# Two attention blocks, each with a feed-forward layer: the second norm folded into the feed-forward, the first norm on GpSimd, the rotation's swap by transfer, and another order of work within a step

## The chip, the cores and the metric

The kernel runs on one core of a Trainium2 chip. The metric is the device time of one execution in microseconds (us). Three runs of the kernel before took 1183.99, 1199.1 and 1211.83 us; the median is 1199.1 us. The engines are called PE (TensorE), DVE (VectorE), ACT (ScalarE), POOL (GpSimd) and SP (SyncE, which here only issues transfers).

## The reference

The input x has 32 batch elements of 256 tokens with 128 channels. Four layers follow, each on a normalised x and added to x; the two feed-forward layers use the same weights:

```
x = x + attn_a(layernorm(x))      # 16 heads of 8 channels, rotation (rope) of q and k, softmax, projection, biases
x = x + ffn(layernorm(x))         # x @ (W + up @ (lo_up @ (lo_down @ down))).T + b
x = x + attn_b(layernorm(x))      # no rotation; each of the four products is scaled and biased
x = x + ffn(layernorm(x))
```

layernorm is (x - mean) / sqrt(var + 1e-5) over the 128 channels. Softmax runs over 256 keys for each of 16 heads. All is float32 in the reference.

## The kernel before, in words

A **turn** is one batch element in one attention block with the feed-forward behind it: 64 turns, the first 32 with the rotation (block a), the last 32 without it (block b, which reads what block a stored in `mid`). The program is software pipelined. In **step** c (from -5 to 67) every engine works on several turns at once: PE takes the scores of turn c, the row maxima of turn c+2, the projections of turn c+4, and so on. Each engine's part of a step is written out by hand: 16 head positions h, and small tables (`PE_AT`, `ACT_AT`, `DVE_AT`, `QK_OUT_AT`, `QUADS_AT`) say behind which head the other work of the step stands; `POOL_ORDER` and `SP_ORDER` give the order of jobs in POOL's and SP's part. Waits on counting semaphores (`reach`) keep the engines in step.

The way of a turn t, with the lines of the profile:

- **First norm** (step t-5): DVE takes the statistics of x (bn_stats, L516) and the variance (L523, L526), POOL the power -0.5 (L372), DVE forms `xn` (L583), PE transposes it (L690), ACT copies it out (L446).
- **q and k** (step t-4): PE multiplies (L704). In block a ACT writes `qk_raw` (L429) and, with the two halves of the partitions exchanged, `qk_swap` (L431, four instructions); POOL multiplies by cosine and sine and adds (L396 to L402). In block b ACT writes `qk` and its bfloat16 part (L426, four instructions).
- **Splits** (step t-3): POOL takes the float32 values apart into three bfloat16 parts (L365, L366, L368). SP sends them to DRAM (`parts`, L282) and reads them back laid out head by head (`stacks`, L321 for qs and three DMAs of L325 for ks; 72 rows in all on each side, so that one bfloat16 product with 72 rows carries the float32 score).
- **Maxima** (step t-2): PE forms the scores token-major (L659, behind the landing of the stacks), DVE takes the maximum of each row (L546, 16 a step, out of two PSUM banks). In step t-1 DVE splits the maxima (`mxp`, L552 and L556), PE transposes them (L697), ACT writes `mrow` (L452) and SP sends it into qs as two more rows (L300).
- **Scores** (step t): PE key-major (L647, three PSUM banks), ACT the exponential (L441, 16 a step), PE the product with the values and with ones for the sums (L672, called a quad here: 8 passes of 4 column groups side by side, 8 quads a step).
- **Sums** (step t+1): ACT copies the result out (`o_sb`, L457) and issues two DMAs that fetch the sums (`rs`, L463); DVE takes the reciprocals (L591); SP sends them to DRAM (L330) and reads them back spread over the partitions (`rb`, two DMAs, L334).
- **Second half of a turn** (steps t+2 to t+4): POOL multiplies (`ctxn`, L377), PE projects (y, L719), DVE adds x and bias (`x1`, L599 or L602; POOL had added the bias to x, `xb`, L385), DVE statistics and variance, POOL power (L357), DVE forms `x1n` (L566), PE transposes (L711), ACT copies (L482), PE multiplies with the feed-forward's weights (z, L733), DVE adds `x1b` (L615; POOL had made x1 + bias, L390), SP stores two turns at a time (L311).

SP issues its transfers one behind the other and waits between them, in the order `parts`, `rows` (mrow and a load of x), `stacks`, `sums` (the store), `reciprocals`.

## Time and profile before

| | |
|---|---|
| median of three runs | 1199.1 us (1183.99 to 1211.83) |
| the profiled execution | 1198.67 us |
| its span, first to last instruction | 1196.9 us |
| mean granted TensorE clock | 0.974 |
| busy: PE / DVE / ACT / POOL | 1099.6 / 1025.5 / 820.3 / 638.5 us |
| DMA: moved, mean rate | 148.56 MB, 124 GB/s |

Busy time is the union of an engine's instructions; waits and the issuing of transfers don't count. The profile gives groups of instructions by line with their mean duration, the waits with the instruction that ended them, the chain of work that ended last, and the time line. An idle stretch is put down to what came last before the engine went on. A landing is when the last part of a transfer has reported.

### The profile page before, as it was taken

To read this page: it belongs to the slowest core of one execution; us is meant where nothing else is said; L and a number is where in the kernel's file an instruction comes from. 1 tells how busy PE (TensorE), PEld (TensorE's weight loads), DVE (VectorE), ACT (ScalarE), POOL (GpSimd) and SP (SyncE) were. 2 spreads that over 40 slices of the span, in tenths; PEclk is the share of its full clock that TensorE was granted. 3 is DMA by queue.
4 is the path that set the end of the run, shared out by engine and by line. 5 is a ranking of instruction groups with operands and counts; after the bars stand their busy time and mean duration, and the time that the engine had idled before them with its cause. 6 is when DMAs were issued, how large, how long until landed. Compare 5 with 4: busy or idle time off the path is not lost.

```text
span 1196.9 us, 30607 instructions
## 1 busy us (share of the span) xinstructions
PE 1099.6 (92%) x9866; PEld 628.8 (53%) x9866; DVE 1025.5 (86%) x2248; ACT 820.3 (69%) x1729; POOL 638.5 (53%) x654
## 2 busy tenths in 40 slices
PE   2699999999999999999999999999999999999994
PEld 1254555554555555555555555555555555556453
DVE  2787999997899999999999989999999999998633
...
GB/s 115 122 101 117 136 140 128 126 148 96 130 137 126 130 143 131 118 135 149 122 135 133 136 124 137 139 132 126 131 145 122 125 133 143 124 136 128 92 39 37
DMA packets 141697, 148.56 MB, mean 124 GB/s; under 512 B 23474, under 2 KB 123954, under 8 KB 132274
## 3 DMA queue, kind: packets, MB, share of 16 engines
...
q8 instruction: 40, 0.66, 0.2%
q14 instruction: 31, 0.25, 0.1%
...
## 4 chain that ended last, share of the span: by engine, by line
PE 51%; DVE 21%; DMA 11%; issue 9%; POOL 4%; SPq 2%; ACT 2%; DVEq 1%; ACTq 0%; POOLq 0%
PE ps_mx L659 13%; PE ps_st L647 13%; PE ps_pv L672 12%; DVE mx L546 9%; DVE x1n L566 6%; DMA ks<-parts_dram 5%; PE ps_small L704 4%; PE ps_small L719 4%; DMA parts_dram<-part 3%; DVE xn L583 3%; PE ps_small L733 2%; PE ps_small L725 2%; DMA rsum_dram<-rinv 1%; PE ps_small L697 1%; DVE mxp L556 1%
## 5 line engine op out<-in xcount | busy, mean ns | idle before, releaser
L441 ACT ACTIVATE pt<-ps_st 128x512 f32<-128x512 f32 x1024 | 594.7, 598 | 286.6 <-PE ps_st L647 239.0
L546 DVE TENSOR_REDUCE mx<-ps_mx 128x2 f32<-128x512 f32 x1024 | 688.3, 683 | 113.8 <-PE ps_mx L659 104.4
L659 PE MATMUL ps_mx<-ks,qs 72*128 72x256 bf16 x2048 | 407.9, 282 | 47.4 <-DMA ks<-parts_dram 23.4
L647 PE MATMUL ps_st<-qs,ks 74*128 74x256 bf16 x2048 | 402.4, 279 | 1.3 <-ACT pt L441 1.0
L672 PE MATMUL ps_pv<-pt,vpad 128*32 128x256 f32 x4096 | 331.8, 396 | 0.2
L647 PEld LDWEIGHTS ps_st<-qs,ks 74*128 74x128 bf16 x2048 | 158.4, 98 | 233.5 <-ACT pt L441 138.5
L659 PEld LDWEIGHTS ps_mx<-ks,qs 72*128 72x128 bf16 x2048 | 184.9, 100 | 131.5 <-DVE mx L546 71.8
L357 POOL TENSOR_TENSOR rstd<-ve,half_neg 128x2 f32<-128x2 f32 x64 | 44.8, 700 | 291.9 <-DVE ve L526 291.7
L672 PEld LDWEIGHTS ps_pv<-pt,vpad 128*32 128x32 f32 x4096 | 81.4, 108 | 110.2 <-issue 98.9
L566 DVE TENSOR_SCALAR x1n<-x,mv,rstd 128x128 f32<-128x128 f32 x128 | 121.9, 955 | 4.1 <-POOL rstd L357 4.1
L372 POOL TENSOR_TENSOR rstd<-ve,half_neg 128x2 f32<-128x2 f32 x64 | 44.2, 690 | 121.0 <-DVE ve L526 116.6
L365 POOL TENSOR_TENSOR part<-qk,part 128x512 bf16<-128x512 f32 x64 | 74.0, 1157 | 49.2 <-ACT part L426 46.6
L377 POOL TENSOR_TENSOR ctxn<-o_sb,rb 128x512 f32<-128x512 f32 x64 | 81.5, 1274 | 9.6 <-DMA rb<-rsum_dram 9.6
L583 DVE TENSOR_SCALAR xn<-xa,mv,rstd 128x128 f32<-128x128 f32 x128 | 73.4, 575 | 9.9 <-POOL rstd L372 9.9
L396 POOL TENSOR_TENSOR qk_cos<-qk_raw,pack_second 128x512 f32<-128x512 f32 x32 | 40.7, 1271 | 71.8 <-ACT qk_swap L431 71.8
L368 POOL TENSOR_TENSOR part<-rest,part 128x512 bf16<-128x512 f32 x64 | 74.0, 1157 | 5.0
L366 POOL TENSOR_TENSOR rest<-qk,part 128x512 f32<-128x512 f32 x64 | 73.9, 1155 | 0.0
L719 PE MATMUL ps_small<-pack_second,ctxn 128*128 128x128 f32 x512 | 69.4, 279 | 3.3 <-POOL ctxn L377 3.3
L719 PEld LDWEIGHTS ps_small<-pack_second,ctxn 128*128 128x128 f32 x512 | 63.7, 196 | 4.6 <-issue 3.7
L431 ACT ACTIVATE qk_swap<-ps_small,pack_first 64x256 f32<-64x256 f32 x128 | 53.0, 462 | 1.5
L457 ACT ACTIVATE o_sb<-ps_pv 128x512 f32<-128x512 f32 x64 | 38.2, 597 | 15.9 <-PE ps_pv L672 14.3
L390 POOL TENSOR_TENSOR x1b<-x,pack_rows 128x256 f32<-128x256 f32 x64 | 46.5, 726 | 0.0
...
## 6 DMA issues: line engine op xcount, KB each, us to landing
...
rb<-rsum_dram SPq DMA_DIRECT2D x128, 128.0 KB
xa<-in_x SPq DMA_DIRECT2D x16, 256.0 KB, 3.0
xr<-in_x SPq DMA_DIRECT2D x16, 256.0 KB, 2.9
mid<-x SPq DMA_DIRECT2D x16, 256.0 KB, 7.0
xa<-mid SPq DMA_DIRECT2D x16, 256.0 KB, 3.3
```

The costliest lines, as they stand in the source:

```text
L365: nc.gpsimd.tensor_tensor(part[:, :, 1], now, part[:, :, 0], ALU.subtract)
L366: nc.gpsimd.tensor_tensor(rest[:, :, :], now, part[:, :, 0], ALU.subtract).then_inc(rest_ok, 1)
L368: nc.gpsimd.tensor_tensor(part[:, :, 2], rest[:, :, :], part[:, :, 1], ALU.subtract).then_inc(parts_ok, 1)
L377: nc.gpsimd.tensor_tensor(ctxn[:, :, :], o_sb[:, n.ring(-2, 2)], rb[:, :, :], ALU.mult).then_inc(norm_ok, 1)
L441: nc.scalar.activation(pt[:, u, h % 4], ps_st[:, ST_BANK[h]], ACT.Exp, scale=float(D) ** -0.5).then_inc(exp_ok, 1)
L546: nc.vector.tensor_reduce(mx[:, n.ring(2, 2), :, h], ps_mx[:, h % 2], AX, ALU.max, negate=True).then_inc(mx_ok, 1)
L566: last = nc.vector.tensor_scalar(x1n[:, i], x1[:, i], mv2[:, i, 0:1], rstd2[:, i:i + 1], ALU.subtract, ALU.mult)
L583: last = nc.vector.tensor_scalar(xn[:, i], xa_now[:, i], mv1[:, i, 0:1], rstd1[:, i:i + 1], ALU.subtract, ALU.mult)
L647: last = mm(ps_st[:, ST_BANK[h], s], ks[0:KALL, r, h, s * 128:s * 128 + 128], qs[0:KALL, r, h, :], start=True, stop=True)
L659: last = mm(ps_mx[:, h % 2, i], qs[0:KMAX, r, h, i * 128:i * 128 + 128], ks[0:KMAX, r, h, :], start=True, stop=True)
L672: last = mm(ps_pv[32 * j:32 * j + 32, r], vpad[:, n.ring(off, 2), s, i, r * 4 + j, :], pt[:, u, j, s], start=(i == 0 and s == 0), stop=(i ...
L719: last = mm(bank[:, i * C:i * C + C], ctxn[:, r, i * 128:i * 128 + 128], woP[a][r], start=(r == 0), stop=(r == 1))
```

## The change

- The **second norm is folded into the feed-forward**. The weights are multiplied once, at the start, by the matrix that takes off the mean (`center`); PE transposes `x1` itself (`x1T`), and the factor 1/sqrt(var + eps) is multiplied onto z when `x2` is formed, in two instructions of 128 columns (tokens lie on partitions there). `x1n` is gone.
- The **first norm** `xn` is formed by POOL, right behind its power.
- The **swap of the rotation** is made by two transfers that SP issues (`swaps`): ACT writes only `qk_raw`, two instructions; `qk_swap` is filled from it. In block b ACT writes `qk` only. POOL makes the bfloat16 parts with two copies and two subtractions (before: three subtractions, and in block a a second sum).
- The **projection's bias** is put into a spare row of the projection matrix that meets the softmax sum times its reciprocal; POOL's `xb` is gone, and the scale of block b is multiplied into the matrix. The **sums** are fetched with one DMA (before: two), the reciprocals read back with one (before: two), `v` is written with one ACT instruction (before: two).
- The **order** within a step is new on all engines, some work moves to another step (x1T, z, rstd2 and x1b one step earlier, `parts` one step earlier, q and k and xnT one step earlier), and there is one step less at the end.

```diff
+VSTEP = 2 * (8 * 32 + 2 * D)
 LN_EPS = 1e-5
-FIRST, LAST = -5, TURNS + 3
+FIRST, LAST = -5, TURNS + 2
-PE_AT = {"z": 0, "xnT": 1, "mrow": 3, "q": 5, "k": 5, "x1nT": 9, "y0": 12, "y1": 12, "v": 13}
-ACT_AT = {"xnT": 3, "o_sb": 3, "sums": 4, "mrow": 3, "x1nT": 9, "v": 13}
-DVE_AT = {"var2": 2, "mxp1": 0, "mxp2": 1, "x2": 1, "st1_0": 2, "st1_1": 3, "var1": 4, "x1n_0": 5, "x1n_1": 6,
-          "xn_0": 7, "xn_1": 8, "recip": 10, "x1": 12, "st2_0": 14, "st2_1": 15}
-
-QK_OUT_AT = [{(0, 0): 5, (1, 0): 6, (0, 1): 7, (1, 1): 7, (0, 2): 9, (1, 2): 9},
-             {(0, 0): 6, (1, 0): 7, (0, 1): 8, (1, 1): 9}]
-
-QUADS_AT = {(0, 0): 6, (0, 1): 7, (1, 0): 9, (1, 1): 10, (2, 0): 14, (2, 1): 17, (3, 0): 18, (3, 1): 19}
-POOL_ORDER = ["splits", "rstd2", "rstd1", "norm", "x1b", "xb", "rope"]
-SP_ORDER = ["parts", "rows", "stacks", "sums", "reciprocals"]
+PE_AT = {'mrow': (1, 11), 'v': (1, 4), 'y0': (-2, 6), 'y1': (-2, 8), 'xnT': (5, 5), 'x1T': (-2, 12), 'z':
+         (-2, 14), 'q': (5, 14), 'k': (5, 15)}
+ACT_AT = {'o_sb': (-1, 2), 'mrow': (1, 10), 'sums': (-1, 5), 'v': (1, 3), 'xnT': (5, 7), 'x1T': (-2, 11)}
+DVE_AT = {'mxp1': (1, 0), 'mxp2': (1, 1), 'st1_0': (5, 0), 'st1_1': (5, 0), 'var1': (5, 0), 'x1': (-2, 7),
+          'st2_0': (-2, 10), 'st2_1': (-2, 10), 'recip': (-1, 9), 'var2': (-2, 13), 'x2': (-3, 0)}
+
+QK_OUT_OFF = 4
+QK_OUT_AT = {0: 0, 1: 0}
+
+QUADS_AT = {(0, 0): 9, (0, 1): 9, (1, 0): 12, (1, 1): 16, (2, 0): 17, (2, 1): 18, (3, 0): 18, (3, 1): 18}
+POOL_ORDER = ['xn', 'norm', 'rope', 'splits', 'rstd2', 'x1b']
+SP_ORDER = ['swaps', 'store', 'stacks', 'reciprocals_out', 'rows', 'parts', 'reciprocals_back']
...
+                if job == "store" and n.c % 2 == 0 and n.has(-3):
+
+                    reach_all(sp, n, (x2_out, 8, -4, 0), (x2_ok, 1, -2, 0))
+                    sp.dma_start(pair_of(out if n.second(-3) else mid, n, -4), x2[:, (n.c - 4) // 2 % 2]
+                                 ).then_inc(x2_out, 16)
+                if job == "swaps" and n.has(4) and not n.second(4):
+
+                    reach_all(sp, n, (qk_ok, 1, 5, 0), (rope_ok, 1, 4, 0), (swaps_in, 32, 4, 0))
+                    for to, of in ((slice(0, 64), slice(64, 128)), (slice(64, 128), slice(0, 64))):
+                        sp.dma_start(qk_swap[to], qk_raw[of, n.ring(4, 2)]).then_inc(swaps_in, 16)
...
-                if job == "reciprocals" and n.has(-1):
-
-                    reach_all(sp, n, (rinv_ok, 1, 0, 0), (rb_in, 32, -1, 0))
+                if job == "reciprocals_out" and n.has(-1):
+
+                    reach_all(sp, n, (rinv_ok, 1, 0, 0), (rb_in, 16, -1, 0))
                     sp.dma_start(rsum_dram, rinv[:, :]).then_inc(rinv_out, 16)
+                if job == "parts" and n.has(4):
+
+                    reach_all(sp, n, (parts_ok, 1, 5, 0), stacked(n, 2))
+                    sp.dma_start(parts_dram[n.ring(4, 2)].rearrange("w s p t -> p (w s) t"),
+                                 part[:, n.ring(4, 2)].rearrange("p w s t -> p (w s) t")).then_inc(parts_out, 16)
+                if job == "reciprocals_back" and n.has(-1):
+
                     reach_all(sp, n, (rinv_out, 16, 0, 0), (norm_ok, 1, -1, 0))
-                    back = rsum_dram.rearrange("(i j c) n -> i j (c n)", i=2, j=4)
-                    for i in range(2):
-                        sp.dma_start(rb[i:128:2], back[i].unsqueeze(1).broadcast_to((4, 16, 512))
-                                     ).then_inc(rb_in, 16)
+                    back = rsum_dram.rearrange("(g c) n -> g (c n)", g=8)
+                    sp.dma_start(rb[:, :, :].rearrange("p r t -> p (r t)"),
+                                 back.unsqueeze(1).broadcast_to((8, 2 * D, 2 * T))).then_inc(rb_in, 16)
...
+                if job == "splits" and n.has(4):
+
+                    now, split = qk[:, n.ring(4, 2)], part[:, n.ring(4, 2)]
+                    if n.second(4):
+                        reach(pool, qk_ok, n, 1, 5)
+                    else:
+                        reach(pool, rope_ok, n, 1, 5)
+                    reach(pool, parts_out, n, 16, 3)
+                    pool.sem_inc(pool_gate)
+                    nc.gpsimd.tensor_copy(split[:, :, 0], now).then_inc(part0_ok, 1)
+                    reach(pool, part0_ok, n, 1, 5)
+                    nc.gpsimd.tensor_tensor(rest[:, :, :], now, split[:, :, 0], ALU.subtract).then_inc(rest_ok, 1)
+                    reach(pool, rest_ok, n, 1, 5)
+                    pool.sem_inc(pool_gate)
+                    nc.gpsimd.tensor_copy(split[:, :, 1], rest[:, :, :]).then_inc(part1_ok, 1)
+                    reach(pool, part1_ok, n, 1, 5)
+                    nc.gpsimd.tensor_tensor(split[:, :, 2], rest[:, :, :], split[:, :, 1], ALU.subtract
+                                            ).then_inc(parts_ok, 1)
...
-                if job == "rstd1" and n.has(5):
+                if job == "xn" and n.has(5):
                     reach(pool, ve1_ok, n, 1, 6)
                     nc.gpsimd.tensor_tensor(rstd1[:, :], ve1[:, :], half_neg[:, :], ALU.pow).then_inc(rstd1_ok, 1)
+                    reach(pool, rstd1_ok, n, 1, 6)
+                    reach(pool, xnT_ps, n, 1, 5)
+                    pool.sem_inc(pool_gate)
+                    xa_now = xa[:, (n.c + 5) // 2 % 2, (n.c + 5) % 2]
+                    for i in range(TT):
+                        last = nc.gpsimd.tensor_scalar(xn[:, i], xa_now[:, i], mv1[:, i, 0:1], rstd1[:, i:i + 1],
+                                                       ALU.subtract, ALU.mult)
+                    last.then_inc(xn_ok, 1)
...
+                if job == "x1b" and n.has(-2):
+
+                    reach(pool, x2_ok, n, 1, -2)
+                    reach(pool, x1_ok, n, 1, -1)
                     nc.gpsimd.tensor_tensor(x1b[:, :, :], x1[:, :, :],
                                             bf_rows.unsqueeze(1).broadcast_to((128, TT, C)), ALU.add
                                             ).then_inc(x1b_ok, 1)
                     reach(pool, qk_ok, n, 1, 5)
-                    nc.gpsimd.tensor_tensor(qk_cos[:, :, :], qk_raw[:, :, :], cos_t, ALU.mult)
+                    nc.gpsimd.tensor_tensor(qk_cos[:, :, :], qk_raw[:, n.ring(4, 2)], cos_t, ALU.mult)
+                    reach(pool, swaps_in, n, 32, 5)
                     nc.gpsimd.tensor_tensor(qk_swap[:, :, :], qk_swap[:, :, :], sin_t, ALU.mult).then_inc(rope_a, 1)
                     reach(pool, rope_a, n, 1, 5)
-                    nc.gpsimd.tensor_tensor(qk[:, n.ring(4, 2)], qk_cos[:, :, :], qk_swap[:, :, :], ALU.add)
-
-                    reach(pool, parts_out, n, 16, 4)
-                    nc.gpsimd.tensor_tensor(part[:, :, 0], qk_cos[:, :, :], qk_swap[:, :, :], ALU.add
+                    nc.gpsimd.tensor_tensor(qk[:, n.ring(4, 2)], qk_cos[:, :, :], qk_swap[:, :, :], ALU.add
                                             ).then_inc(rope_ok, 1)
...
+            def qk_out(n, w, off):
+
+                src = small(n, "qk", off)[:, w * T:(w + 1) * T]
+                if n.second(off):
+                    return nc.scalar.activation(qk[:, n.ring(off, 2), w], src, ACT.Identity, scale=scal[:, w:w + 1],
                                                 bias=cols[1][:, w:w + 1])
-                if lot == 0:
-                    return nc.scalar.activation(qk_raw[:, w], src, ACT.Identity, bias=cols[0][:, w:w + 1])
-                to, of = (slice(0, 64), slice(64, 128)) if lot == 1 else (slice(64, 128), slice(0, 64))
-                return nc.scalar.activation(qk_swap[to, w], src[of], ACT.Identity, bias=cols[0][of, w:w + 1])
+                return nc.scalar.activation(qk_raw[:, n.ring(off, 2), w], src, ACT.Identity, bias=cols[0][:, w:w + 1])
...
+                    if due("sums"):
+                        off = ACT_AT["sums"][0]
+                        reach(act, rsum_in, n, 16, off)
+                        reach(act, rinv_ok, n, 1, off)
+                        reach(act, o_ok, n, 1, off + 1)
+                        act.dma_start(rs[:, :], o_sb[D:128:2 * D, n.ring(off, 2)]).then_inc(rsum_in, 16)
+                    for w, at in QK_OUT_AT.items():
...
+                nc.vector.tensor_scalar(center[:, :], ident, -1.0 / C, None, ALU.add)
...
+                for r in range(2):
+                    nc.vector.tensor_scalar(woP[1][r], woP[1][r], scal[:, 3:4], None, ALU.mult).then_inc(setup_dve, 1)
+                dve.wait_ge(setup_dve, 7)
+
+                for a in range(2):
+                    nc.vector.scalar_tensor_tensor(woP[a][0], bo_rows[a], ident[:, D:D + 1], woP[a][0],
+                                                   ALU.mult, ALU.add).then_inc(setup_dve, 1)
+                dve.wait_ge(setup_pe, 5)
+                nc.vector.tensor_copy(wfT, ps_pv[:, 1, 0:128]).then_inc(setup_dve, 1)
...
+                reach(dve, stats_sem, n, 1, off + 1)
+                dve.sem_inc(dve_gate)
...
+                        if due(f"st1_{i}"):
+                            off = DVE_AT[f"st1_{i}"][0]
                             if i == 0:
-                                reach(dve, rstd2_ok, n, 1, -2)
-                                reach(dve, x1nT_ps, n, 1, -3)
-                            last = nc.vector.tensor_scalar(x1n[:, i], x1[:, i], mv2[:, i, 0:1], rstd2[:, i:i + 1],
-                                                           ALU.subtract, ALU.mult)
-                            if i == 1:
+                    if due("var1"):
+                        off = DVE_AT["var1"][0]
+                        reach(dve, xn_ok, n, 1, off)
+                        variance(st1, mv1, ve1, n, off, stats1, aggr1, ve1_ok)
+                    if due("x1"):
+
+                        off = DVE_AT["x1"][0]
+                        reach(dve, y_ps, n, 1, off + 1)
+                        reach(dve, xr_in, n, 8, off + 2 - (n.c + off) % 2)
+                        reach(dve, x1T_ps, n, 1, off)
+                        reach(dve, x1b_ok, n, 1, off)
+                        nc.vector.tensor_tensor(x1[:, :, :], tiles(small(n, "y", off)),
+                                                xr[:, (n.c + off) // 2 % 2, (n.c + off) % 2], ALU.add
+                                                ).then_inc(x1_ok, 1)
...
+                        for i in range(TT):
+                            last = nc.vector.scalar_tensor_tensor(
+                                x2[:, (n.c + off) // 2 % 2, (n.c + off) % 2, i], tiles(small(n, "z", off))[:, i],
+                                rstd2[:, i:i + 1], x1b[:, i], ALU.mult, ALU.add)
+                        last.then_inc(x2_ok, 1)
```

**DVE, from the split of the maxima in a steady step on.** Before:

```order
L552 CAST mxp<-mx 128x2x16
L546 TENSOR_REDUCE mx<-ps_mx 128x2
L556 TENSOR_TENSOR mxp<-mx,mxp 128x2x16
L615 TENSOR_TENSOR x<-ps_small,x1b 128x256
L546 TENSOR_REDUCE mx<-ps_mx 128x2
L523 BN_AGGR mv<-st 128x2 x2
L526 TENSOR_SCALAR ve<-mv 128x2
L516 BN_STATS st<-xa 128x6
L546 TENSOR_REDUCE mx<-ps_mx 128x2
L516 BN_STATS st<-xa 128x6
L546 TENSOR_REDUCE mx<-ps_mx 128x2
L523 BN_AGGR mv<-st 128x2 x2
```

and with the change (`x` is x1 where it is read from xr, x2 where x1b is read):

```order
L577 CAST mxp<-mx 128x2x16
L540 BN_STATS st<-xa 128x6 x2
L549 BN_AGGR mv<-st 128x2 x2
L552 TENSOR_SCALAR ve<-mv 128x2
L629 SCALAR_TENSOR_TENSOR x<-ps_small,rstd,x1b 128x128 x2
L570 TENSOR_REDUCE mx<-ps_mx 128x2
L582 TENSOR_TENSOR mxp<-mx,mxp 128x2x16
L570 TENSOR_REDUCE mx<-ps_mx 128x2 x6
L607 TENSOR_TENSOR x<-ps_small,xr 128x256
L570 TENSOR_REDUCE mx<-ps_mx 128x2 x2
L599 RECIPROCAL rinv<-rs 128x32
```

The statistics, variance and x2 stand together behind the first head of the step instead of being spread over it; xn and x1n, which followed in the four heads after the rows shown of before, are in no place; the reciprocal stands behind the tenth maximum instead of the eleventh.

**SP, one step of block a in which x is stored, with what each transfer waits for.** Before:

```order
L282 DMA parts_dram<-part 128x6x256 [waits stacks_in_even,parts_ok]
L300 DMA qs<-mrow 2x16x256 [waits xr_in,xb_ok,mrow_ok,mrows_in]
L275 DMA xr<-in_x 128x4x128
L321 DMA qs<-parts_dram 72x1x4096 [waits st_ps,parts_out]
L325 DMA ks<-parts_dram 24x1x4096 x3
L311 DMA mid<-x 128x4x128 [waits x2_ok]
L330 DMA rsum_dram<-rinv 128x32 [waits rb_in,rinv_ok]
L334 DMA rb<-rsum_dram 64x1x512 [waits norm_ok,rinv_out]
```

and with the change:

```order
L296 DMA qk_swap<-qk_raw 64x512 [waits swaps_in,rope_ok,qk_ok]
L296 DMA qk_swap<-qk_raw 64x512
L290 DMA mid<-x 128x4x128 [waits x2_ok]
L305 DMA qs<-parts_dram 72x1x4096 [waits st_ps,parts_out]
L309 DMA ks<-parts_dram 24x1x4096 x3
L333 DMA rsum_dram<-rinv 128x32 [waits rb_in,rinv_ok]
L325 DMA qs<-mrow 2x16x256 [waits xa_in,xn_ok,mrow_ok,mrows_in]
L283 DMA xa<-in_x 128x4x128
L337 DMA parts_dram<-part 128x6x256 [waits stacks_in_even,parts_ok]
L343 DMA rb<-rsum_dram 128x1x512 [waits norm_ok,rinv_out]
```

The two swaps and the store now stand ahead of the stacks, the reciprocals go out behind the stacks and come back at the end of the step, and `parts` has moved behind `rows`, for a turn one later.

## Rows read from the trace of the kernel before

**Rows 1.** The page, part 1: span; busy time, share and count by engine.
```profile
span 1196.9 us, 30607 instructions
...
PE 1099.6 (92%) x9866; PEld 628.8 (53%) x9866; DVE 1025.5 (86%) x2248; ACT 820.3 (69%) x1729; POOL 638.5 (53%) x654
```
**Rows 2.** Instructions that touch mxp: duration min/median/max in ns, first and last start.
```profile
L552 DVE CAST mxp<-mx x64: 163/172/1002, 48.7 to 1148.5; 128x32 bf16<-128x32 f32 x64
```
**Rows 3.** Windows: length, busy us (count) of PE, PEld, DVE, ACT, POOL; granted clock, DMA share, GB/s.
```profile
280.00:300.00 20.00, 18.02 (x123) 9.70 (x124) 12.57 (x30) 10.91 (x23) 9.94 (x10) 0.73 0.32 85
400.00:417.50 17.50, 16.56 (x158) 9.59 (x155) 16.45 (x36) 13.00 (x28) 12.40 (x13) 1.00 0.50 143
600.00:617.20 17.20, 16.62 (x159) 9.51 (x155) 15.96 (x36) 12.43 (x26) 7.42 (x9) 1.00 0.49 136
```
**Rows 4.** Groups by line: count, busy us, mean ns, idle before and what ended it.
```profile
L546 DVE TENSOR_REDUCE mx<-ps_mx 128x2 f32<-128x512 f32 x1024 | 688.3, 683 | 113.8 <-PE ps_mx L659 104.4
...
L659 PE MATMUL ps_mx<-ks,qs 72*128 72x256 bf16 x2048 | 407.9, 282 | 47.4 <-DMA ks<-parts_dram 23.4 <-DVE mx L546 14.6
...
L566 DVE TENSOR_SCALAR x1n<-x,mv,rstd 128x128 f32<-128x128 f32 x128 | 121.9, 955 | 4.1 <-POOL rstd L357 4.1
...
L368 POOL TENSOR_TENSOR part<-rest,part 128x512 bf16<-128x512 f32 x64 | 74.0, 1157 | 5.0
...
L583 DVE TENSOR_SCALAR xn<-xa,mv,rstd 128x128 f32<-128x128 f32 x128 | 73.4, 575 | 9.9 <-POOL rstd L372 9.9
...
L390 POOL TENSOR_TENSOR x1b<-x,pack_rows 128x256 f32<-128x256 f32 x64 | 46.5, 726 | 0.0
...
L615 DVE TENSOR_TENSOR x<-ps_small,x1b 128x256 f32<-128x256 f32 x64 | 26.6, 415 | 6.7 <-PE ps_small L733 5.0 <-issue 1.7
```
**Rows 5.** The chain that ended last, from 686 to 728 us, its transfers: start, us, what.
```profile
686.20 6.10 DMA rsum_dram<-rinv
...
693.58 5.82 DMA parts_dram<-part
699.41 0.81 SPq L321
...
701.68 7.92 DMA ks<-parts_dram
709.72 0.39 PE ps_mx L659 x2
```
**Rows 6.** The same chain, pieces of PE further on.
```profile
722.89 0.89 PE ps_small L719 x8
...
725.11 0.22 PE ps_mx L659 x2
725.33 0.57 PE ps_pv L672 x8
725.89 0.32 PE ps_st L647 x2
```
**Rows 7.** Instructions that touch part: from the issue of a transfer of it to its landing.
```profile
DMA to landing us min/median/max: 2.7/4.3/7.2
```
**Rows 8.** The page, part 6: transfers issued, KB each, median us from issue to landing.
```profile
xa<-in_x SPq DMA_DIRECT2D x16, 256.0 KB, 3.0
```
**Rows 9.** Time line, 270 to 302 us: start, us, instruction, idle time before it.
```profile
276.44 1.10 ACTq L463 DMA_DIRECT2D rs<-o_sb  x2
...
286.66 0.35 DVE L591 RECIPROCAL rinv<-rs 128x32 f32<-128x32 f32 x1 [2.83 <-DMA rs<-o_sb]
...
287.62 0.39 PE L659 MATMUL ps_mx<-ks,qs 72*128 72x256 bf16 x2 [1.41 <-DVE mx L546]
```
**Rows 10.** The chain that ended last, from 1168 us to the end.
```profile
1173.90 1.73 DMA rs<-o_sb
...
1178.04 4.92 DMA rb<-rsum_dram
...
1189.97 1.00 DVE x1n L566 x2
```

347 lines of the change are left out of this document (149 added, 198 removed).

## The prediction

> **What bounds the kernel now.** I read the totals first [rows 1]: PE is busy for 92% of the span and DVE for 86%, so neither share alone names the limit. The length of a step comes next. The split of the maxima runs once a step, in steps -1 to 62, first at 48.7 and last at 1148.5 us [rows 2]: 63 steps take 1099.8 us, 17.46 each, with 48.7 us ahead of them and 48.4 us behind them to the end of the span. The windows show a quiet step of each block [rows 3]: in block a DVE is busy for 16.45 and PE for 16.56 of 17.50 us, in block b 15.96 and 16.62 of 17.20.
>
> The groups [rows 4] show what fills DVE: 16 maxima of 683 ns a step, then x1n with 955 ns an instruction and xn with 575, both on 128 columns. PE waits for DVE's maxima and for the stacks (14.6 and 23.4 us of its 47.4 idle ahead of L659).
>
> The third limit doesn't show in any busy share. In the chain [rows 5] the reciprocals' transfer, issued at 686.20, lands at 692.30; then `rb` is issued, `parts` takes from 693.58 to 699.40, the stacks from 699.41 to 709.60, and PE starts 0.12 us later. From 692.30 to 709.60 are 17.3 us, a whole step in which no engine computes: stacks, reciprocals (which land only behind the stacks), `rb`, `parts`, stacks. So three loops of nearly one length lie side by side, and taking work off DVE alone would bring little.
>
> What PE needs at least: a pair of score passes 0.22 us, a quad 0.57 and 0.10 more for the pair behind it, the eight passes of y 0.89 [rows 6]. 32 pairs are 7.04, 8 quads 5.4, and the small products 3.3 (y 0.89, v and z half of it each, q and k four passes of twice the columns 0.89, three pairs of transposes and rows 0.66): 15.7 us.
>
> **The change, part by part, for one step.**
>
> *DVE.* Gone are x1n, 121.9 us / 64 = 1.90, and xn, 73.4 / 64 = 1.15 [rows 4]. x2 becomes two instructions of 128 columns where one of 256 took 415 ns: between 0 and 0.42 more, I take 0.25. The variance now stands right behind its statistics and waits for DVE's own results: 0.3, an estimate from the 0.07 by which quiet neighbours overlap in such rows and a short wait each. From a mean of 16.2: 13.5 to 14.0. DVE no longer sets the step.
>
> *What is left of DVE beside POOL.* The split of the maxima takes 163 ns when it is quiet and up to 1002 [rows 2], about as long as a POOL instruction, 1157 ns [rows 4]: it waits for POOL. The Trainium skill (GPSIMD Engine Reference, Key points) says that GpSimd shares its SBUF interfaces with VectorE and contends with its instructions in a two-port mode or with two SBUF inputs; x1n's 955 against 575 agrees, and the rule speaks against giving POOL more. By it the four such instructions left in a step (two splits, two ve) may each wait; the rival below prices that from the rows.
>
> *POOL.* In block a one 512-column instruction is added in the splits and one taken from the rope, in block b one is added (1.16); xb (0.73) goes, xn comes: two of 128 columns, between 0.4 and twice 0.73. Sum: 12.4 becomes 12.0 to 13.2, and 7.42 becomes 8.3 to 9.4 [rows 3, 4], under the step. Its order matters more. Norm now stands ahead of rope and splits, and `rb` is issued behind `parts`, so in block a there is a loop: norm, three of rope, four of splits (8 of 1.16 to 1.27 us, 9.3 to 10.2), two issues (1.0), `rb` 4.92 [rows 10]: 15.2 to 16.1 us. It is just under or at the step.
>
> *ACT* loses four of six q and k instructions in block a, two of four in block b and one of two issues for the sums; it was at 13.0 and 12.4 us and limits nothing. Costed at nothing: even without this its 4 us of idle time cover its work.
>
> *SP.* The old loop is cut: the reciprocals come back at the end of the step and `parts` no longer waits behind them. Stacks (10.2 us) and `parts` (2.7 us where nothing is ahead of it [rows 7]) with one issue make 13.3. What is new stands ahead of the stacks: the two swaps, 256 KB, like a load of x that lands after 3.0 us [rows 8], waiting for ACT behind head 1, and in every second step the store, which waits for x2 behind DVE's head 0, some 3.3 us into the step. Then 3.3 + 0.4 + 10.2 = 13.9, and the bytes of store and swaps ahead on the way add 0.5 to 1.5 each: 14.4 to 16.5 us, against PE's wish at 15.6. In odd steps it is 1 to 2 us less. I take 0.6 us of waiting in a step with a store, 0.3 in the mean. What would be late next is `mrow`, which leaves ACT behind head 10 and is wanted 4 us later at head 0.
>
> *The sums.* `rs` was issued behind head 4 and wanted behind head 10; at 276.44 it was issued, and the reciprocal, due at 283.8, waited 2.83 us for it [rows 9]. Now it is 5 and 9: two heads less, at about 1.1 us each, leave 3.5 to 5.2 us. One DMA instead of two lands after 0.5 + 1.7 = 2.2 us when alone [rows 10], and after 10 us in the worst case seen beside stacks [rows 9]. Before, it went out just ahead of the stacks; now they are on their way already. The Trainium skill (DMA: Bandwidth & Descriptors, Queues, rings and completion order) says that each DMA engine takes the queue rows in turn, a packet at a time, so a DMA of ACT's queue would be delayed but not held to the end of SP's; no row isolates that. From the rows I take 4.5 us, nearer the free value since it has half the pieces, and 0.4 us of waiting a step that reaches PE.
>
> *Head and tail.* The first stacks depend on constants, POOL and transfers as before: 48.7 stays, 48.5 taken. At the end x1n (1.00) and its two handovers are gone, PE's and ACT's work on x1 lies beside the statistics, and two issues fewer (1.1) precede the last `rb`; two more quads come behind the last scores (+1.2). 48.4 becomes 43 to 45; 44 taken.
>
> **The sum.** PE 15.7, less 0.3 for quads that now stand side by side, plus 0.3 for DVE and PE not meeting head by head (the heads without quads ask 0.44 to 0.9 of PE and 0.7 of DVE), plus 0.3 and 0.4 from above: 16.4, less 0.1 because PE's waits overlap: 16.3 us a step. 48.5 + 63 x 16.3 + 44 = 1119.4 us of span; the profiled execution had 1.8 us around its span, so 1121. That execution (1198.67) lies at the median, so no correction.
>
> **The rivals.**
>
> 1. *Only PE is left* (0.15). For: DVE and SP are both freed by 2 us or more. Against: the loop through `rb` in block a. 15.6 us a step: 48.5 + 983 + 44 + 2 = 1077.
>
> 2. *A loop stays at the old length* (0.13). The four instructions of DVE that wait for POOL each lose what the worst one lost, 0.84: 13.8 + 3.4 = 17.2; or store and swaps push the stacks to 16.5 and more. For: POOL in block a is busy in three quarters of the step. Against: the mean of all POOL work is under that in block b, and the maxima don't wait for POOL. 17.1 a step: 1172; 17.4: 1191.
>
> 3. *The sums come late in every step, and it is slower* (0.08). `rs` starts behind the stacks' issue in each step and lands after 6.5 us or more instead of 4.5. The reciprocal and all maxima behind it wait 2.5; two PSUM banks and two quads cover 0.7, so PE stands still for about 1.8: 17.7 with what else is in the sum. Such a wait does more: behind a 1.41 us stop of PE [rows 9] the granted clock of the window was 0.73 [rows 3], the lower level of 1.2 GHz for part of it, which costs some 5 us; once in eight steps adds 0.6. 18.4 a step gives 1254. It decides from a landing of about 6 us on. Against: half the pieces, and the transfer of block b is ahead of the store's step only every second time.
>
> **The numbers.** The forecast's own case has 0.64, and spans 15.9 to 16.9 a step, 1096 to 1159. The predicted time is 1121. The range leaves out most of rival 3 and the upper end of rival 2: 1077 to 1180. A change under 2% (24 us) can't be told from none here, the three runs alone spread by 28. Faster by over 2%, below 1175: the forecast, rival 1 and half of rival 2, 0.84; within 2%: the rest of rival 2 and the mild form of rival 3, 0.09; slower: 0.07.
>
> **What would show it.** Mean step from the split of the maxima: 16.3, block a some tenths longer than block b. DVE busy for under 14.5 us a step, PE for over 15.5 of 16.3. No wait of SP for the reciprocals' landing between stacks and `parts`. Waits of the reciprocal for `rs`: under 0.5 us a step; if it is 2 or more with the clock below 1, rival 3. PE's waits for the stacks: in steps with a store. POOL's norm waiting for `rb` in block a. The forecast is wrong if a wait of PE outside these (for `mrow` or for y) shows over 0.5 us a step.

## The result, and the profile after

The changed kernel takes 1288.2 us (median of 10 runs, 1281.3 to 1309.9), the kernel before 1198.6 in the same session (10 runs): ratio 1.079, 95% interval 1.074 to 1.084. It is slower by 8%. Some executions of one kernel lie over 1.5% above its fastest, at a lower granted clock; the ratios are formed without them, the medians with them. The forecast was 1121 us, faster, with a range of 1077 to 1180. What happened is what the third rival describes, with more force than it was priced at.

The totals of the changed kernel's page, to be held against [rows 1]: DVE falls from 1025.5 to 850.5 us, as it should, but PE, which has less to do, rises from 1099.6 to 1125.1, and the row of the granted clock has a digit under 9 in 23 of its 40 slices. In the chain that ended last the transfer of the sums (`rs`), 16 KB a step, holds a quarter of the span.

```profile
span 1295.2 us, 30546 instructions
...
PE 1125.1 (87%) x9868; PEld 710.6 (55%) x9868; DVE 850.5 (66%) x2062; ACT 731.4 (56%) x1473; POOL 664.2 (51%) x750
...
PEclk9998897879889898789899898898998988889988
...
PE 59%; DMA 26%; issue 5%; DVE 3%; ACT 1%; POOL 1%; ACTq 0%; DVEq 0%; POOLq 0%
DMA rs<-o_sb 26%; PE ps_pv L690 17%; PE ps_st L665 14%; PE ps_mx L677 13%; PE ps_small L722 6%; PE ps_small L751 3%; DVE mx L570 2%; PE ps_small L743 2%; PE ps_small L737 2%; ACT pt L453 1%; DVE rinv L599 0%; POOL ctxn L403 0%; PE ps_small
```

The waits (what waited and for what: us in total, times, longest). Waits for the sums were 10.1 us in 7 times before.

```profile
DVE rinv L599 <- DMA rs<-o_sb: 155.3, 44, 5.7
...
PE ps_mx L677 <- DVE mx L570: 132.4, 56, 5.0
...
PE ps_mx L677 <- DMA ks<-parts_dram: 4.3, 1, 4.3
```

The split of the maxima, once a step (count, ns min/median/max, first and last start):

```profile
L577 DVE CAST mxp<-mx x64: 169/171/283, 50.8 to 1253.2; 128x32 bf16<-128x32 f32 x64
```

63 steps take 1202.4 us, 19.09 each (17.46 in [rows 2]), with 50.8 us ahead and 42.0 behind. The maximum of 283 ns says something else: this instruction took up to 1002 ns in [rows 2] and is now slowed by nothing of that kind.

One step of block a, the chain that ended last, from 510 to 530 us (start, us, what):

```profile
510.45 9.73 DMA rs<-o_sb
520.55 0.64 DVE mx L570
521.24 0.61 PE ps_mx L677 x2
521.85 1.01 PE ps_pv L690 x8
522.86 0.54 PE ps_st L665 x2
...
529.50 0.22 PE ps_mx L677 x2
529.72 0.57 PE ps_pv L690 x8
```

and the time line of the same step (start, us, instruction, idle time before it in brackets):

```profile
508.32 0.85 SPq L305 DMA_DIRECT2D qs<-parts_dram  x1
...
509.22 2.06 SPq L309 DMA_DIRECT2D ks<-parts_dram  x3
...
510.45 0.60 ACTq L465 DMA_DIRECT2D rs<-o_sb  x1
...
520.28 0.35 DVE L599 RECIPROCAL rinv<-rs 128x32 f32<-128x32 f32 x1 [5.56 <-DMA rs<-o_sb]
...
521.24 0.61 PE L677 MATMUL ps_mx<-ks,qs 72*128 72x256 bf16 x2 [4.95 <-DVE mx L570]
```

The stacks' four issues run from 508.32 to 511.28, the sums' one is issued at 510.45 in the middle of them. 9.7 us pass before the reciprocal may start; DVE had nothing to wait for but it since 514.7. In DVE's program the maxima of PE's two banks stand behind the reciprocal (the first runs at 520.55), and PE stands still for 4.95 us. Then the chain shows a second price: at 521 a quad takes 1.01 us and a pair of score passes 0.43 to 0.54, at 529 0.57 and 0.22. The windows of the same stretch (columns as in [rows 3]) say why; the granted clock is at full speed, then at half of it (1.2 of 2.4 GHz), then full again:

```profile
510.00:518.00 8.00, 6.29 (x60) 4.28 (x58) 4.26 (x7) 5.86 (x13) 7.26 (x8) 0.99 0.56 135
518.00:528.00 10.00, 6.76 (x31) 4.19 (x32) 4.18 (x11) 1.79 (x3) 2.19 (x3) 0.50 0.33 101
528.00:533.00 5.00, 5.00 (x61) 2.60 (x60) 4.24 (x14) 3.07 (x7) 2.18 (x3) 0.99 0.35 70
```

In the trace's semaphore events the last piece of the stacks lands at 519.99 and the sums at 520.17. The records of the DMA packets show what happens in between (queue: packets, MB, share of the 16 DMA engines; from 510.5 to 515 us, then from 515 to 520; q1 is SP's queue, q10 that of ACT, which carries the sums alone):

```profile
q1 hardware_dynamic: 100, 0.70, 62.0%
...
q1 hardware_dynamic: 69, 0.39, 32.2%
q10 hardware_dynamic: 136, 0.02, 3.2%
```

Until 515 not one of the sums' 136 packets has moved, while those of the stacks do; the first starts at 515.36, 4.9 us after the issue. So it goes all along: in 57 of 64 steps the sums land 0.1 to 0.2 us behind the stacks that were issued ahead of them, however far ahead. In the last four no stacks are under way: there the first packet starts 1.3 us after the issue, and the sums land 1.24 us after the end of it, on the same queue of ACT. Three others differ. Block b shows both cases side by side, since only every second step has a store of x2 that holds the stacks back:

```profile
903.48 0.79 SPq L305 DMA_DIRECT2D qs<-parts_dram  x1
...
905.45 0.17 DVE L577 CAST mxp<-mx 128x32 bf16<-128x32 f32 x1
...
910.08 0.61 ACTq L465 DMA_DIRECT2D rs<-o_sb  x1
...
914.29 0.34 DVE L599 RECIPROCAL rinv<-rs 128x32 f32<-128x32 f32 x1
...
920.82 0.17 DVE L577 CAST mxp<-mx 128x32 bf16<-128x32 f32 x1
...
922.70 0.40 SPq L290 DMA_DIRECT2D out<-x  x1
...
923.29 0.81 SPq L305 DMA_DIRECT2D qs<-parts_dram  x1
...
925.45 0.61 ACTq L465 DMA_DIRECT2D rs<-o_sb  x1
...
935.06 0.35 DVE L599 RECIPROCAL rinv<-rs 128x32 f32<-128x32 f32 x1 [5.21 <-DMA rs<-o_sb]
...
936.02 0.61 PE L677 MATMUL ps_mx<-ks,qs 72*128 72x256 bf16 x2 [4.60 <-DVE mx L570]
```

Here the stacks are issued 2 us ahead of the step's begin (905.45), land at 912.64, the sums at 912.84, and the reciprocal at 914.29 waits for nothing: 15.37 us for the step. In the next one the store waits for x2 until 922.70, the stacks follow, and the sums, issued 4.6 us into the step as before, land at 935.04, 14.2 us into it instead of 7.4. The next step begins at 943.33: 22.5 us. Block b alternates like this from end to end, 15.3 or 15.4 us and 20.0 to 22.7; in block a, where the swaps stand ahead of the stacks as well, the median step has 20.4 us.

### The profile page after: what moved, and what is told of

Read it like the earlier page. It is cut to its first block, busy times and chain, and to the rows that moved or that the text cites. A ratio compares the mean times of both kernels' runs of the same rounds, so it can differ in the third digit from the quotient of the medians.

```text
span 1295.2 us, 30546 instructions
## 1 busy us (share of the span) xinstructions
PE 1125.1 (87%) x9868; PEld 710.6 (55%) x9868; DVE 850.5 (66%) x2062; ACT 731.4 (56%) x1473; POOL 664.2 (51%) x750
## 4 chain that ended last, share of the span: by engine, by line
PE 59%; DMA 26%; issue 5%; DVE 3%; ACT 1%; POOL 1%; ACTq 0%; DVEq 0%; POOLq 0%
DMA rs<-o_sb 26%; PE ps_pv L690 17%; PE ps_st L665 14%; PE ps_mx L677 13%; PE ps_small L722 6%; PE ps_small L751 3%; DVE mx L570 2%; PE ps_small L743 2%; PE ps_small L737 2%; ACT pt L453 1%; DVE rinv L599 0%; POOL ctxn L403 0%; PE ps_small L729 0%; PE ps_small L708 0%; PE ps_small L715 0%
## 5 line engine op out<-in xcount | busy, mean ns | idle before, releaser
L677 PE MATMUL ps_mx<-ks,qs 72*128 72x256 bf16 x2048 | 431.2, 295 | 136.8 <-DVE mx L570 132.4
L690 PE MATMUL ps_pv<-pt,vpad 128*32 128x256 f32 x4096 | 306.8, 408 | 0.0
L665 PEld LDWEIGHTS ps_st<-qs,ks 74*128 74x128 bf16 x2048 | 182.7, 102 | 177.2 <-issue 115.4
L690 PEld LDWEIGHTS ps_pv<-pt,vpad 128*32 128x32 f32 x4096 | 102.9, 112 | 108.6 <-issue 62.0
L599 DVE RECIPROCAL rinv<-rs 128x32 f32<-128x32 f32 x64 | 22.4, 349 | 155.3 <-DMA rs<-o_sb 155.3
L396 POOL TENSOR_SCALAR xn<-xa,mv,rstd 128x128 f32<-128x128 f32 x128 | 102.5, 806 | 15.7 <-POOL rstd L390 15.7
L375 POOL TENSOR_TENSOR rest<-qk,part 128x512 f32<-128x512 f32 x64 | 74.0, 1157 | 5.2
L722 PE MATMUL ps_small<-xnT,pack_first 128*128 128x256 f32 x128 | 56.8, 544 | 3.0 <-ACT xnT L484 3.0
L751 PE MATMUL ps_small<-pack_first,x1T 128*128 128x128 f32 x256 | 56.2, 362 | 1.1 <-ACT x1T L496 1.1
L751 PEld LDWEIGHTS ps_small<-pack_first,x1T 128*128 128x128 f32 x256 | 50.3, 274 | 4.3 <-ACT x1T L496 1.7
L722 PE MATMUL ps_small<-xnT,pack_second 128*128 128x256 f32 x128 | 50.0, 480 | 0.0
```

Source lines behind the costliest of these rows:

```text
L375: nc.gpsimd.tensor_tensor(rest[:, :, :], now, split[:, :, 0], ALU.subtract).then_inc(rest_ok, 1)
L396: last = nc.gpsimd.tensor_scalar(xn[:, i], xa_now[:, i], mv1[:, i, 0:1], rstd1[:, i:i + 1], ALU.subtract, ALU.mult)
L665: last = mm(ps_st[:, ST_BANK[h], s], ks[0:KALL, r, h, s * 128:s * 128 + 128], qs[0:KALL, r, h, :], start=True, stop=True)
L677: last = mm(ps_mx[:, h % 2, i], qs[0:KMAX, r, h, i * 128:i * 128 + 128], ks[0:KMAX, r, h, :], start=True, stop=True)
L690: last = mm(ps_pv[32 * j:32 * j + 32, r], values(n.ring(off, 2), s, i, r * 4 + j), pt[:, u, j, s], start=(i == 0 and s == 0), stop=(i == 1 ...
L722: last = mm(bank[:, w * T:(w + 1) * T], (wqT, wkT)[w][a], xnT[:, n.ring(off, 4)], start=True, stop=True)
```

## The experiments

The theory of all that follows (**theory 1**): a small transfer that is issued while the stacks are on their way lands only with them, 9 to 12 us after their first issue; the reciprocal behind head 9 comes earlier than that; DVE, PE and then the clock pay. Against it stood: **A**, the one transfer of eight rows that replaced two is slow by its form; **B**, the wait is where a slowness of other origin shows.

**1. The sums ahead of the stacks.**

```diff
-SP_ORDER = ['swaps', 'store', 'stacks', ...
+SP_ORDER = ['swaps', 'store', 'sums', 'stacks', ...
+                if job == "sums" and n.has(-1):
+                    reach_all(sp, n, (rsum_in, 16, -1, 0), (rinv_ok, 1, -1, 0), (o_ok, 1, 0, 0))
+                    sp.dma_start(rs[:, :], o_sb[D:128:2 * D, n.ring(-1, 2)]).then_inc(rsum_in, 16)
```

(The same lines leave ACT's program.)

> Edit: the transfer of the sums leaves ACT's queue and stands in SP's order just ahead of the stacks (it waits there for o_sb); nothing else is changed. Theory 1 (a transfer issued while the stacks are under way lands only with them): the sums land 2 to 3 us after their issue in every step, the reciprocal behind head 9 waits for nothing, PE's waits for the maxima (132 us) fall below 30, the granted clock has no stretches at the lower level in the steady part, and the step falls from 19.1 to between 15.4 and 16.3 us: 1062 to 1121 us in all. Rival A (the one transfer of eight rows is slow by its form): it still lands 5 us or more after its issue, and the time stays above 1180. Rival B (the wait for the sums is only where a slowness of other origin shows, such as the bunched quads or POOL): the wait for the sums goes, another takes its place, and the time stays above 1240.

1123.3 us (4 runs, 1117.9 to 1132.4); ratio to before 0.950 (0.942 to 0.958). The sums, issued first, land 1.2 to 1.3 us after the end of their issue in 62 of 64 steps (1.6 at most), and the reciprocal waits for them not once. A is dead: the same transfer in the same form is quick. The edit changes two things, the order and the queue; that ACT's queue alone isn't slow show the last four steps of the changed kernel, with the same 1.24 us on it. The step is 16.29 us, at the upper end of what was expected, and its waits (us in total, times, longest) name the remainder:

```profile
PE ps_st L663 <- DMA qs<-mrow: 50.2, 57, 1.6
...
PE ps_mx L675 <- DVE mx L568: 5.2, 12, 1.4
```

It is the same thing one transfer later. The stacks now go out 4.6 us into the step instead of 2.3 and land at 14.5; the rows of the maxima, issued at 10.3, land behind them at 14.9 and are wanted at head 0 of the next step.

**2. The price of the wait alone.**

```diff
-                        reach(dve, rsum_in, n, 16, off + 1)
-                        nc.vector.reciprocal(rinv[:, :], rs[:, :])...
+                        nc.vector.reciprocal(rinv[:, :], ones_rs[:, :])...
```

(Not shown: the tile of ones and its filling, a wait of POOL for `o_sb` that the reciprocal had covered, and one wait of SP for the sums at the very end. The output isn't normalised by the sums.)

> Edit: DVE takes the reciprocal of a constant tile and does not wait for the sums, whose transfer is issued as before (so the output is not normalised by the sums). This is the price of the wait alone, with the order of all queues kept. Theory 1: the step falls to 15.4 to 16.3 us, 1062 to 1121 us in all. Rival A gives the same here. Rival B: above 1240.

1072.1 us (2 runs), ratio 0.905 (0.898 to 0.913). Every queue has its old order, and B is dead too. Nearly all steps have 15.4 us, 15.48 in the mean. From its page:

```profile
span 1067.4 us, 30496 instructions
...
PE 1015.7 (95%) x9868; PEld 658.5 (62%) x9868; DVE 855.0 (80%) x2062; ACT 727.2 (68%) x1473; POOL 663.8 (62%) x751
...
PEclk9999999999999999999999999999999999999997
```

Its page beside that of the changed kernel splits the price: span 1295.2 - 1067.4 = 227.8 us, of which PE's busy time (the same work) is 1125.1 - 1015.7 = 109.4, the clock's share, and the rest, 118.4, is PE standing still. 3.6 us a step: 1.9 of waiting and 1.7 of lower clock. This is the price of the wait with all that hangs on it: the reciprocals' way out and the rows of the maxima, which stand behind it in SP's order, come earlier too.

**3. The form again.**

```diff
-                        act.dma_start(rs[:, :], o_sb[D:128:2 * D, n.ring(off, 2)]).then_inc(rsum_in, 16)
+                        for i in range(2):
+                            act.dma_start(rs[64 * i:64 * i + 64, :], o_sb[64 * i + D:64 * i + 64:2 * D, n.ring(off, 2)]
+                                          ).then_inc(rsum_in, 16)
```

(Not shown: the two waits now count 32 instead of 16.)

> Edit: the sums go in two transfers of four rows each, as in the kernel before, still on ACT's queue behind head 5. Theory 1: no better than the changed kernel, 1270 to 1310 us, since both are still issued behind the stacks. Rival A: the reciprocal's wait falls to under 1 us a step and the time to 1130 or less.

1301.1 us (2 runs). The reciprocal waits 169.0 us in 45 times (155.3 in 44 with one transfer). The form does nothing, as far as two runs tell.

**4. The same fault put into the kernel before.**

```diff
-ACT_AT = {"xnT": 3, "o_sb": 3, "sums": 4, ...
+ACT_AT = {"xnT": 3, "o_sb": 3, "sums": 6, ...
```

> Edit: the kernel before the change, with one number changed: ACT issues the sums behind head 6 instead of head 4, so that they follow the stacks' issue instead of preceding it. Theory 1: they land with the stacks, 7 to 9 us after their issue; the reciprocal behind head 10 waits 2 us or more in most steps, its way out and back starts about 1.4 us later than now and the step grows from 17.5 to 18.5 to 19.5 us: 1260 to 1320 us. Rivals A and B: two heads later (about 2 us) with a landing of 2.5 us, which the gap of six heads mostly holds: 1199 to 1220 us.

1423.4 us (2 runs, 1411.6 and 1435.3) against 1185.4: one number costs 19 to 20%. The step is 20.9 us, well over what was expected of it. The long pieces of the chain from 700 to 900 us are nearly all one thing:

```profile
718.22 9.98 DMA rs<-o_sb
762.45 9.06 DMA rs<-o_sb
806.69 8.77 DMA rs<-o_sb
829.11 10.10 DMA rs<-o_sb
```

Medians of block a say how: the sums are issued 6.2 us into the step instead of 4.4, the stacks at 5.2 (5.1 before), and the sums land at 16.4 instead of 10.8, now 0.2 us behind the stacks. The expectation left two things out. Here the reciprocals' way out and back stands ahead of `parts` in SP's order, so each late landing also delays the next stacks; and the wait came with the lower clock in nearly every step (mean 0.861). The kernel before stood 0.7 us away from this; where it came nearest, it is the 2.83 us of [rows 9].

The theory needs one correction from the same traces. It isn't all or nothing: in the kernel before, ACT issued the sums ahead of the stacks in nearly every step, and how far ahead decided. In 43 steps with a lead of 0.8 us or more they took 3.6 us in the median (one over 5); in 14 with less than 0.5 us, 6.6 us (13 of them over 5, the longest 10.1), and yet they landed 1.6 us or more ahead of the stacks' last piece. In number 7 below, in 17 steps that issue both at the same time, they took 6.5 us and landed 3.6 us ahead of that piece. So the sums wait for the pieces issued ahead of them, and for the end of the stacks only when they are issued a microsecond or more behind their start.

**5. The reciprocal moved behind the landing.**

```diff
-          'st2_0': (-2, 10), 'st2_1': (-2, 10), 'recip': (-1, 9), ...
+          'st2_0': (-2, 10), 'st2_1': (-2, 10), 'recip': (-1, 13), ...
-SP_ORDER = ['swaps', 'store', 'stacks', 'reciprocals_out', 'rows', 'parts', 'reciprocals_back']
+SP_ORDER = ['swaps', 'store', 'stacks', 'rows', 'reciprocals_out', 'parts', 'reciprocals_back']
```

> Edit to the changed kernel: the reciprocal stands behind head 13 instead of head 9, and SP sends the rows of the maxima ahead of the reciprocals instead of behind them; the transfer of the sums stays where it is, behind the stacks. Theory 1: the sums have landed with the stacks 11 to 13 us into the step when the reciprocal comes at 12.8; its wait falls from 2.4 us a step to under 0.3, the rows no longer wait for it, and the step becomes that of the kernel with the constant, 15.4 to 15.9 us: 1066 to 1096 us in all, faster than the kernel before by 8% or more. Rival: what was saved comes back in the next step, because the reciprocals now return only 3.5 to 4.5 us into it and y stands behind head 6 (6 us): PE waits 0.5 to 1.5 us for y in each step, 1100 to 1160 us.

1107.0 us (6 runs, 1090.0 to 1114.7); ratio 0.921 (0.913 to 0.930), from the runs of 1090.0 and 1100.0, so by the median the gain is a point less. The direction holds, the size not quite: 20.2 us of waiting in 21 times are left instead of next to none. With a store ahead the stacks land up to 15.7 us into a step, and the reciprocal is due at 12.8.

**6. xn back on DVE, in kernel 5.**

```diff
+                    if h in (4, 5) and n.has(5):
+                        i = h - 4
...
+                        last = nc.vector.tensor_scalar(xn[:, i], xa[:, ...
-PE_AT = {... 'xnT': (5, 5), ...
+PE_AT = {... 'xnT': (5, 7), ...
-ACT_AT = {... 'xnT': (5, 7), ...
+ACT_AT = {... 'xnT': (5, 9), ...
```

> Edit to the kernel of the experiment before: xn goes back from GpSimd to DVE (behind heads 4 and 5, transposed behind head 7). DVE's busy time rises from 13.3 to about 14.5 us a step, still under PE's 15.4. If only PE's work is left as a limit, the time is within 1% of that experiment's. Rival: DVE's lead over PE is already too small, or its instructions are slowed by GpSimd's traffic: 0.4 to 1 us a step more, 25 to 65 us.

1163.5 us (4 runs), 56 more than kernel 5. PE waited 74.7 us in 60 times for the new xn: I had put its transposes too close behind it. So this run doesn't tell load from placement; number 11 tries again.

**7. SP's loop cut in the kernel before.**

```diff
-SP_ORDER = ["parts", "rows", "stacks", "sums", "reciprocals"]
+SP_ORDER = ["parts", "back", "rows", "stacks", "sums", "reciprocals"]
...
-                    reach_all(sp, n, (rinv_out, 16, 0, 0), (norm_ok, 1, -1, 0))
+                if job == "back" and n.has(-2):
+                    reach_all(sp, n, (rinv_out, 16, -1, 0), (norm_ok, 1, -2, 0))
```

> Edit to the kernel before the change: SP no longer waits for the reciprocals' landing between the stacks and the parts; the way back (rb) is issued in the next step behind the parts. Nothing else. If three loops of nearly one length lay side by side (DVE 16.2, PE at least 15.7, SP 17.3), cutting SP's alone gives 16.5 to 17.0 us a step, 1140 to 1170 us. Rival: SP's loop only followed the step that DVE and PE set; then 1180 to 1200 us, no change.

1278.3 us (4 runs), ratio 1.078, slower, which neither theory had. In block a the two issues of `rb` now stand ahead of the rows and the stacks; the stacks land 18.0 us into a step instead of 15.5, the sums at 12.8 instead of 10.8, and the step is 20.6. Block b is undisturbed and stays at its old length (median 17.21 against 17.23). A piece of its chain in block b (start, us, what) shows a loop that the prediction didn't have:

```profile
887.90 0.25 ACT mrow L454
...
888.21 0.69 SPq L300
...
889.12 0.40 SPq L275
...
889.71 0.83 SPq L321
...
891.98 9.59 DMA ks<-parts_dram
...
901.69 0.39 PE ps_mx L661 x2
```

ACT's `mrow`, behind head 3, then SP's rows, the load of x, the issues of the stacks, 9.59 us of them, PE's head 0: 13.8 us, and from there to the next `mrow` the three heads. The rows stood ahead of the stacks and tied them to the step, whatever became of the reciprocals. The loop has the length of the step; that it holds the step is argued from this chain and not shown, since no run cuts it alone, and in block b PE waits for the stacks only 2.9 us in 5 times.

**8. xn on GpSimd in the kernel before.**

```diff
-                        if h == DVE_AT[f"xn_{i}"] and n.has(5):
...
+                        last = nc.gpsimd.tensor_scalar(xn[:, i], xa[:, (n.c + 5) // 2 % 2, (n.c + 5) % 2, i], mv1[:, i, 0:1],
```

> Edit to the kernel before the change: xn moves from DVE to GpSimd (two instructions of about 0.8 us a step), nothing else. If SP's loop of 17.3 us is a limit of its own, 1.15 us less on DVE brings under 1%: 1185 to 1200 us. Rival: DVE alone set the step, which falls with it to 16.4 us: 1130 to 1150 us. A third way: x1n's and the other shared instructions of DVE wait for the added work of GpSimd, 1200 to 1230 us.

1182.8 us (4 runs) against 1188.5. Three runs took 1182.1 to 1187.1 us, under 1% as expected, one took 1160.0, which is 2.4%; so the size isn't settled. The profile is of a run of 1183.4 us. In it the blocks differ. In block a the median step falls from 17.41 to 16.64, so DVE was a limit there, and some steps of 19 to 23 us eat part of it up; in block b the median stays (17.23 both times), and PE's waits for the stacks there rise from 2.3 us in 3 times to 20.4 in 18.

**9. The store behind the stacks, in kernel 5.**

```diff
-SP_ORDER = ['swaps', 'store', 'stacks', 'rows', ...
+SP_ORDER = ['swaps', 'stacks', 'store', 'rows', ...
```

> Edit to the kernel with the reciprocal behind head 13: SP issues the store of x2 behind the stacks instead of ahead of them, so that the stacks no longer wait behind the store for x2 (DVE behind head 0). Theory 1: the stacks and with them the sums land 1.5 to 2.5 us earlier in the steps with a store, the 21 waits of the reciprocal left (20 us) fall below 5 us, and block b runs at 15.4 in every step; block a keeps its swaps ahead of the stacks. Mean step 15.4 to 15.8 us, 1065 to 1090 us in all, against 1107. Rival: the 35 us that lie between that kernel and the one with the constant are not the sums' landing but y waiting for the reciprocals' way back; then within 1% of it.

1079.0 us (6 runs, 1074.2 to 1083.0); ratio to before 0.898 (0.893 to 0.903). This version beats both kernels: 10% under the one before, 16% under the changed one (whose median is of another session), and within 7 us of the kernel that doesn't wait at all. From its page, and then from its waits:

```profile
span 1079.8 us, 30546 instructions
...
PE 1024.9 (95%) x9868; PEld 662.3 (61%) x9868; DVE 849.4 (79%) x2062; ACT 728.1 (67%) x1473; POOL 665.6 (62%) x750
...
PEclk9977999999999999999999999989999999999997
```

```profile
DVE rinv L599 <- DMA rs<-o_sb: 2.6, 4, 1.2
```

The stacks land 10.4 us into a step of block b and 11.7 into one of block a, the sums mostly 0.2 to 0.4 behind; four waits of 2.6 us in all are left.

**10. The store alone, in the changed kernel.**

```diff
-SP_ORDER = ['swaps', 'store', 'stacks', 'reciprocals_out', ...
+SP_ORDER = ['swaps', 'stacks', 'store', 'reciprocals_out', ...
```

> Edit to the changed kernel, nothing else: the store of x2 behind the stacks; the reciprocal stays behind head 9. In block b the changed kernel alternates between 15.3 us (no store; the stacks start with the step and land 7.2 us into it, the sums with them) and 21.3 us (store; they land at 14). Theory 1: without the store ahead every step of block b is of the first kind, 15.3 to 15.6 us, and block a, where the swaps stay ahead of the stacks, keeps 19 to 20.5: 1180 to 1215 us in all. Rival: what costs is the store's own traffic beside the stacks, wherever it is issued; then block b stays at 18 to 19 us and the time at 1265 to 1300.

1214.8 us (2 runs), 73 us less than the changed kernel by one exchanged pair of jobs, and at the upper end of theory 1's range; the rival is out. In the mean block b falls from 18.4 to 16.15 us a step, more than the 15.3 to 15.6 expected, and block a has 19.8. What theory 1 missed: in block b the stacks start with the step and not 2 us ahead of it, so the sums land 10.1 us into it and the reciprocal still waits, 114.2 us in 55 times over both blocks.

**11. xn on DVE in the best kernel.** The edit of number 6 on kernel 9, with PE's transposes behind head 9 and ACT's copy behind 11.

> Edit to the best kernel so far (reciprocal behind head 13, store behind the stacks): xn goes back from GpSimd to DVE behind heads 4 and 5, and this time PE transposes it behind head 9 instead of 5 (7 in the earlier try, where PE waited 75 us in 60 times for it), ACT takes it behind head 11. If the earlier 50 us were only this wait, the step is again 15.4 to 15.7 us and the time within 1.5% of that kernel's 1079. Rival: DVE's 14.6 of 15.4 us leave too little lead in the heads with x1, xn and the statistics, PE waits for maxima there: 15.9 to 16.5 us a step, 1110 to 1150 us.

1174.6 us (6 runs), 96 more than kernel 9. PE waits for xn only 12.0 us in 3 times, and the step is 17.19 us, above even what the rival asked for. The waits are at the maxima (times and longest behind the sum), and at a product that waits for ACT's later copy:

```profile
PEld ps_mx L678 <- DVE mx L562: 76.8, 100, 1.5
...
PE ps_mx L678 <- DVE mx L562: 47.4, 88, 1.1
...
PE ps_small L730 <- ACT xnT L476: 38.5, 57, 0.7
```

DVE does 14.5 us of work in a step of 17.2. PE stood 8.0 us at the maxima in kernel 9, so of the 97 us that the span is longer, 39 are more waiting there and 38.5 are the wait for ACT's copy. In this placement, then, a load that fits easily into the step as a sum doesn't fit into it head by head; whether it would in another, and whether ACT's copy would be late at its old place, isn't shown.

**12. Both edits, 7 and 8, in the kernel before.**

> Edit to the kernel before the change: both single edits together, SP's loop cut (rb issued in the next step behind the parts) and xn on GpSimd. Read in block b, where each alone left the step at 17.2 us and no sums are late. If DVE's loop and SP's loop each held 17.2 by itself, both together give 15.9 to 16.6 us there. Rival: something third (PE with ACT, or order) holds it at 17.2: 16.9 us or more in block b. In block a the cut pushes the sums behind the stacks as it did alone, so the time in all is 1200 to 1260 us under the first, over 1260 under the second.

1268.8 us (4 runs, 1255.2 to 1282.2; the profile is of the slowest). In block b the median step is 16.92, the mean 17.30: at the rival's bound, with some steps of 15.8 us, and the total doesn't decide either. PE waits there 17.6 us in 16 times for the stacks (2.9 in 5 in number 7). That fits the loop through `mrow`, the rows and the stacks, which neither edit touches, but doesn't prove it.

## Why the prediction was wrong

**The step that failed** is the paragraph on the sums. It took a landing of 4.5 us, "nearer the free value since it has half the pieces", from a range of 2.2 to 10 whose upper end was drawn from [rows 9]. From it came a term of 0.4 us a step. Measured: 9.7 us in the step shown (2.2 to 10.0 in the steps with stacks under way, median 7.3), and not a duration at all but a date: the stacks' landing; what the term stood for cost 3.6 us a step (number 2). The paragraph saw that the stacks would be on their way already and then treated it as a mere delay. The rule it leaned on, that the DMA engines take the queue rows in turn (the Trainium skill, DMA: Bandwidth & Descriptors, Queues, rings and completion order), would have a small transfer of another queue overtake the rest of a large one. No run here shows that: issued well behind the stacks' start, the sums are held to their end in the changed kernel and in numbers 3, 4, 9 and 10, and in the step shown none of their packets moves for 4.9 us. Whether the DMA engines hold them or something ahead of these isn't shown. The prediction also had a like case before its eyes: of [rows 5] it says that the reciprocals, 16 KB as well, land only behind the stacks. The kernel before had the answer in its trace: the 2.83 us of [rows 9] was such a step, held 10.1 us with the sums issued 0.4 us ahead of the stacks; one step further, with the sums issued behind them in each turn, stands the case that occurred. A range that wide, whose upper end gives another sign, is not to be settled by a guess for one end.

**Rival 3** had the mechanism, the place and the threshold (about 6 us). Its size: the reciprocal's wait 2.5 us a step, measured 155.3 / 64 = 2.43; PE standing still 1.8, measured 1.9; the lower clock 0.6, measured 1.7, since it came behind every stop of PE of 3 us or more and most of the shorter ones from 1.7 us on, and not once in eight steps. 18.4 us were forecast for the step, 19.09 came. The sign set for it came too: 2 us or more a step with the clock below 1, measured 2.43 with 0.900. What was wrong was its chance of 0.08.

**The other terms held.** DVE: 850.5 / 64 = 13.3 us (13.5 to 14 forecast, a little too much). POOL: 10.4 in the mean of both blocks (10.2 to 11.3). PE's floor: steps without any wait have 15.37 (15.7 less 0.3). The tail is 42.0 (44), the head 50.8 (48.5). What was added for DVE and PE not meeting, 0.3, and for the stacks behind store and swaps, 0.3, was hardly there: number 2 has 15.48 a step and 1072 us, beside the 1077 of rival 1. The delay by the store that was costed as a wait of PE for the stacks never reached PE (4.3 us, once); it reached the sums instead. Two additions in the prediction are off, and nothing hangs on them: 13.9 us with 0.5 to 1.5 for store and swaps each make 14.9 to 16.9, not 14.4 to 16.5, and the chances of the forecast, rival 1 and half of rival 2 make 0.855, not 0.84.

**Rival 2** was out. The split of the maxima isn't slowed any more (283 ns at most), and x1n, the slowest instruction of the kind, is gone. That the new placement did away with the collision is likely, since POOL is as busy as before (664.2 us, 638.5 before), but no run tests it.

**The three loops.** That taking work off DVE alone would bring little was about right in sum (number 8) and half right in cause: block a had DVE as a limit. In block b SP has two loops of the step's length: the one through the reciprocals, which the prediction named from the chain, and the one through `mrow` and the rows, which it didn't. Cutting the first alone brought nothing there (number 7), and with DVE relieved as well little (number 12); that the second held the rest is argued and not shown. The change cuts both, since its rows are issued behind the stacks, and takes DVE off as well, and it reaches PE's floor as soon as the sums are out of the way (number 2): this much is shown.
